# Decay factors in PSUM for three linear-attention scans, and a new order of transfers in attention

## The edit

In the gated stage ScalarE writes the decay over the product of x and the key weights in PSUM, in bank 2 for even chunks and bank 0 for odd ones, after it has made k from it; the product of chunk c+1 now waits until chunk c-1 is scanned. In the other two stages VectorE copies the constant decays once to one column of PSUM, and the scan broadcasts that. The norm's transposes and the full v move to other banks; in the lightning stage v shares bank 1 with the gate. In attention, SyncE issues all transfers of maxima; the stores and stacks of chunks 2 and 3 are issued after the maxima of steps 1 and 3 have landed, and the plan may also place unread products in the banks of the scores.

```diff
--- before.py
+++ after.py
@@ -239,11 +239,13 @@
                 ready = [w for w in can if can[w][0] <= pe]
                 what = min(ready, key=lambda w: can[w][1]) if ready else min(can, key=lambda w: can[w])
 
-                while can[what][0] - pe > 0.25 and free <= pe:
+                n = GH * su + sj
+                bank_free = n < GH * NU and (n < 3 or exp_end[n - 3] + 0.06 <= pe) if n < 3 or len(exp_end) > n - 3 else False
+                while can[what][0] - pe > 0.25 and (free <= pe or bank_free):
                     if not whole:
                         pe, whole = max(pe, *row) + SWITCH, True
                     pe += FILL / 2400 + 0.01
-                    plan.append(("fill", slots))
+                    plan.append(("fill", slots) if free <= pe else ("fill scores", n))
                 pe = max(pe, can[what][0])
                 if what in ("max", "scores") and whole:
                     pe += SWITCH
@@ -641,7 +643,6 @@
                 max_link = sem("a_max_link")
                 max_split = sem("a_max_split")
                 max_set = [sem(f"a_max_set{j}") for j in range(GH)]
-                EARLY = 4
                 st_ready = sem("a_st_ready")
                 exp_done = sem("a_exp_done")
                 pv_done = sem("a_pv_done")
@@ -663,11 +664,14 @@
                     @block.sync
                     def _(sp):
                         stack(sp, 1)
-                        for c in (2, 3):
-                            store(sp, c)
-                            stack(sp, c)
-                        for k in range(EARLY, NS):
+                        for k in range(NS):
                             set_maxima(sp, k)
+                            if k in (1, 3):
+                                c = (k + 3) // 2
+                                for j in range(GH):
+                                    sp.wait_ge(max_set[j], 16 * (k + 1))
+                                store(sp, c)
+                                stack(sp, c)
                         for j in range(GH):
                             sp.wait_ge(max_set[j], 16 * NS)
                         sp.wait_ge(loaded, 16 * LOADS)
@@ -809,9 +813,16 @@
                                 pe.wait_ge(ring_read, m - 1)
                             nc.tensor.matmul(ps[:, RB + 2 * (m % 2), 0:320], identb[:], cstb[:, 0:320], start=True, stop=True)
 
+                        def fill_scores(n):
+                            if n >= ST:
+                                pe.wait_ge(exp_done, n - ST + 1)
+                            nc.tensor.matmul(ps[:, n % ST, 0:320], identb[:], cstb[:, 0:320], start=True, stop=True)
+
                         for what, n, *j in PLAN:
                             if what == "fill":
                                 fill(n)
+                            if what == "fill scores":
+                                fill_scores(n)
                             if what == "max":
                                 scores_for_max(n)
                             if what == "scores":
@@ -840,8 +851,6 @@
                                 act.wait_ge(st_ready, GH * n + j[0] + 1)
                                 nc.scalar.activation(probs[:, n % 2, j[0], off:CH], ps[:, (GH * n + j[0]) % ST, off:CH],
                                                      ACT.Exp, scale=float(HD) ** -0.5).then_inc(exp_done, 1)
-                            if what == "turn max" and n < EARLY:
-                                set_maxima(act, n)
                             if what == "values":
                                 k = UNIT[n][0]
                                 if n + 1 == u0[k + 1]:
@@ -1009,7 +1018,6 @@
             q = take(2 * CH).rearrange("p (b t) -> p b t", b=2)
             k = take(2 * CH).rearrange("p (b t) -> p b t", b=2)
             spare = take(2 * CH)
-            dec = spare.rearrange("p (b t) -> p b t", b=2)
             upd = take(2 * CH)
             SB, ZB = HD + 4, HD
             LAG = 4
@@ -1023,7 +1031,7 @@
             g1 = low_rank[0:HD, :].rearrange("p (b t) -> p b t", b=2)
 
             UB = 4
-            upd = [half[:, i * CH:(i + 1) * CH] for half in (upd, low_rank if kind == "gated" else spare) for i in (0, 1)]
+            upd = [half[:, i * CH:(i + 1) * CH] for half in (upd, spare) for i in (0, 1)]
             negb = take(1)
             VB = 4
             vd = take(VB * CH).rearrange("p (b t) -> p b t", b=VB)
@@ -1037,7 +1045,10 @@
             v_full_out = sem(name + "_v_full_out")
             v_stored = sem(name + "_v_stored")
             v_loaded = [sem(f"{name}_v_loaded{b}") for b in range(VB)]
-            norm = Norm(name, x, xn, NT, 1e-5)
+            norm = Norm(name, x, xn, NT, 1e-5, banks=(1, 7))
+
+            decay_set = sem(name + "_decay_set")
+            decay_bank = (2, 0) if kind == "gated" else (0, 0)
             rep_ready = sem(name + "_rep_ready")
             negb_ready = sem(name + "_negb_ready")
             kq_ready = sem(name + "_kq_ready")
@@ -1119,6 +1130,10 @@
                             dve.wait_ge(scanned, n - UB + 1)
                         nc.vector.tensor_tensor(upd[n % UB], v_in, k[:, n // HD % 2, :], ALU.mult).then_inc(upd_ready, 1)
 
+                    if kind != "gated":
+                        column = C_RET if kind == "retention" else C_LT
+                        nc.vector.tensor_copy(ps[:, 0, 0:1], cst[:, column:column + 1]).then_inc(decay_set, 1)
+                        dve.wait_ge(decay_set, 1)
                     update(0)
                     for n in range(NC * HD):
                         c = n // HD
@@ -1129,8 +1144,7 @@
                             dve.wait_ge(z_ready, n - SB + 1)
                         if c >= 1:
                             dve.wait_ge(scanned, n - HD + 1)
-                        a = dec[:, c % 2, :] if kind == "gated" else \
-                            cst[:, C_RET if kind == "retention" else C_LT:][:, 0:1].to_broadcast([P, CH])
+                        a = ps[:, decay_bank[c % 2], :] if kind == "gated" else ps[:, 0, 0:1].to_broadcast([P, CH])
                         nc.vector.tensor_tensor_scan(
                             out=state[:, n % SB, :], data0=a, data1=upd[n % UB],
                             initial=0.0 if c == 0 else state[:, (n - HD) % SB, CH - 1:CH],
@@ -1155,12 +1169,12 @@
                         act.wait_ge(kq_ready, 2 * c + 1)
                         if c >= 2:
                             act.wait_ge(z_ready, (c - 1) * HD)
-                        pk = ps[:, 2, :]
+                        pk = ps[:, decay_bank[c % 2] if kind == "gated" else 2, :]
                         if kind == "gated":
-                            nc.scalar.activation(dec[:, c % 2, :], pk, ACT.Sigmoid, bias=col["key_b"])
                             if c == 0:
                                 act.wait_ge(negb_ready, 1)
-                            nc.scalar.activation(k[:, c % 2, :], pk, ACT.Sigmoid, bias=negb, scale=-1.0).then_inc(kq_out, 1)
+                            nc.scalar.activation(k[:, c % 2, :], pk, ACT.Sigmoid, bias=negb, scale=-1.0)
+                            nc.scalar.activation(pk, pk, ACT.Sigmoid, bias=col["key_b"]).then_inc(kq_out, 1)
                         elif kind == "retention":
                             nc.scalar.copy(k[:, c % 2, :], pk).then_inc(kq_out, 1)
                         else:
@@ -1187,7 +1201,7 @@
                             act.wait_ge(v_full_ready, c + 1)
                             if c >= 2:
                                 act.wait_ge(v_stored, 16 * (c - 1))
-                            nc.scalar.activation(v_full[:, c % 2, :], ps[:, 0, :],
+                            nc.scalar.activation(v_full[:, c % 2, :], ps[:, 1, :],
                                                  ACT.Silu if kind == "lightning" else ACT.Copy).then_inc(v_full_out, 1)
                         if e == 2 and kind == "lightning":
                             act.wait_ge(g_ready, c + 1)
@@ -1210,7 +1224,10 @@
                         for j, weight in enumerate((wk, wq)):
                             if c >= 1:
                                 pe.wait_ge(kq_out, 2 * c - 1 + j)
-                            nc.tensor.matmul(ps[:, 2 + j, :], w[weight][:], xT[:, o], start=True, stop=True).then_inc(kq_ready, 1)
+                            if c >= 2 and kind == "gated" and j == 0:
+                                pe.wait_ge(scanned, (c - 1) * HD)
+                            bank = decay_bank[c % 2] if kind == "gated" and j == 0 else 2 + j
+                            nc.tensor.matmul(ps[:, bank, :], w[weight][:], xT[:, o], start=True, stop=True).then_inc(kq_ready, 1)
 
                     def add_product(n):
 
@@ -1247,10 +1264,13 @@
                             pe.wait_ge(norm.out, NC if c == 0 else c + 2)
                             if c >= 1:
                                 pe.wait_ge(v_full_out, c)
-                            nc.tensor.matmul(ps[:, 0, :], w[wv][:], xT[:, (c + 1) * CH:(c + 2) * CH],
```

(4 more changed lines are left out.)

## The computation

```python
# the order of the stages (T = 2048 tokens, 128 features, 16 heads of 8)
x = x + attention(layernorm(x))          # causal softmax, q and k normalised
x = x + channel_mix(layernorm(x))
x = x + gated_linear(layernorm(x))       # stage "gated"
x = x + channel_mix(layernorm(x))
x = x + retention(layernorm(x))          # stage "retention"
x = x + experts(layernorm(x))            # 8 experts, top 2
x = x + lightning(layernorm(x))          # stage "lightning"
x = x + experts(layernorm(x))

# gated: k = sigmoid(x @ key_w.T + key_b), v and q from x @ vq_w.T
upd   = (1.0 - k)[..., :, None] * v[..., None, :]
decay = k[..., :, None]
kv[t] = decay[t] * kv[t-1] + upd[t]      # a scan over the tokens
h     = einsum('nthd,nthde->nthe', q, kv) @ out_w.T + out_b
# retention: the same recurrence with one constant decay per head,
#   then a norm over each head and all tokens, and Wo
# lightning: constant decay per head, silu on q, k and v,
#   a layernorm, a sigmoid gate (x @ Wg1 @ Wg2), and Wo
# attention
scores = einsum('bshd,bthd->bhst', q / sqrt(8), k), masked above the diagonal
out    = softmax(scores) @ v, then W_out
```

## The kernel as it stood

| What | Value |
|---|---|
| measured, median of 3 | 1269.7 us |
| profiled execution, its own time | 1268.4 us |
| its span | 1266.7 us |
| TensorE busy | 989.5 us (78%) |
| VectorE busy | 873.5 us (69%) |
| ScalarE busy | 511.3 us (40%) |
| GpSimd busy | 479.7 us (38%) |
| mean granted TensorE clock | 0.871 of full speed |
| 96 scans, line 1134 | 124.0 us for 64, 60.6 us for 32 |

### One profiled run, no edit

How to read it: one execution, slowest core, us unless ns; L and a number is a source line. 1 busy time by engine, 2 the same in 40 slices (tenths; PEclk the granted TensorE clock), 3 DMA queues, 4 the chain that set the end, 5 groups by cost and what they waited for, 6 DMA issues and landing times. The chain is left out here.

```text
span 1266.7 us, 17452 instructions
## 1 busy us (share of the span) xinstructions
PE 989.5 (78%) x5892; PEld 500.1 (39%) x5892; DVE 873.5 (69%) x1502; ACT 511.3 (40%) x1048; POOL 479.7 (38%) x506
## 2 busy tenths in 40 slices
PE   5477899899999999686767775399984985369994
PEld 3222222222222333544453223166661544236663
DVE  6957889898988830889878985633337997643335
ACT  5234577687877776320021101033334321113333
POOL 2311110011101112248834883146642797136662
PEclk9657889899999999789868986599996997679997
DMA  6881000000000000511001101011112110101114
GB/s 134 175 192 19 1 1 1 1 1 2 1 1 1 2 3 7 193 58 51 9 1 33 51 17 33 13 32 42 43 37 75 59 34 1 34 21 42 43 43 116
DMA packets 50204, 51.45 MB, mean 41 GB/s; under 512 B 7668, under 2 KB 39804, under 8 KB 50108
## 3 DMA queue, kind: packets, MB, share of 16 engines
q1 hardware_dynamic: 44888, 40.06, 12.4%
q0 software_dynamic: 4992, 10.23, 3.0%
q10 hardware_dynamic: 240, 0.05, 0.0%
HBM read 33.22 MB, written 16.91 MB: 40 GB/s over the span
## 5 line engine op out<-in xcount | busy, mean ns | idle before, releaser
L720 DVE TENSOR_REDUCE mpart<-ps 128x2 f32<-128x1024 f32 (+3 forms) x320 | 325.3, 1061 | 59.4 <-PE ps L771 34.2
L841 ACT ACTIVATE arena<-ps 128x512 f32<-128x512 f32 (+3 forms) x640 | 292.1, 542 | 143.2 <-PE ps L788 133.9
L788 PE MATMUL ps<-arena 51*128 51x512 bf16 (+3 forms) x640 | 182.3, 372 | 14.9 <-ACT arena L841 6.2
L1085 POOL TENSOR_TENSOR arena<-arena 128x512 f32<-128x512 f32 x96 | 148.6, 1559 | 64.9 <-DVE arena L1134 63.7
L771 PE MATMUL ps<-arena 51*128 51x512 bf16 (+3 forms) x640 | 149.9, 383 | 21.2 <-DVE mpart L720 15.7
L802 PE MATMUL ps<-arena,w 128*32 128x512 f32 (+3 forms) x1280 | 160.5, 575 | 2.9 <-ACT arena L841 2.5
L690 POOL TENSOR_SCALAR_AFFINE_SELECT arena<-arena 128x512 f32<-128x512 f32 x64 | 40.6, 634 | 313.8 <-ACT arena L841 231.3
L1669 ACT ACTIVATE arena<-ps 128x512 f32<-128x512 f32 x78 | 46.6, 597 | 219.6 <-PE ps L1732 163.4
L1579 DVE COPY arena<-ps 128x128 f32<-128x128 f32 x78 | 22.8, 292 | 154.4 <-PE ps L1722 146.5
L1134 DVE TENSOR_TENSOR_SCAN arena<-cst,arena 128x512 f32<-128x512 f32 x64 | 124.0, 1959 | 2.0 <-POOL arena L1090 2.0
L788 PEld LDWEIGHTS ps<-arena 51*128 51x128 bf16 x640 | 50.2, 95 | 174.5 <-ACT arena L841 136.4
(11 more groups left out here) (263 smaller groups left out, 1525.6 us busy)
## 6 DMA issues: line engine op xcount, KB each, us to landing
w<-in_w SPq DMA_DIRECT2D x2, 2048.0 KB, 11.4
arena<-results SPq DMA_DIRECT2D x16, 256.0 KB, 4.9
arena<-q_stack SPq DMA_DIRECT2D x8, 384.0 KB
arena<-k_stack SPq DMA_DIRECT2D x8, 384.0 KB
arena<-g_v SPq DMA_DIRECT2D x9, 256.0 KB
arena<-r_v SPq DMA_DIRECT2D x9, 256.0 KB, 3.6
arena<-l_v SPq DMA_DIRECT2D x9, 256.0 KB, 3.6
tokens<-arena SPq DMA_DIRECT2D x8, 256.0 KB, 2.4
```

Source lines behind the costliest of these rows:

```text
L720: nc.vector.tensor_reduce(out=mpart[:, 2 * pl:2 * pl + 2, t, kc], in_=ps[:, bank:bank + 2, 0:width], axis=AX.X, op=ALU.max).then_inc(ring_ ...
L788: nc.tensor.matmul(ps[:, n % ST, off:CH], rows(Ks, j % 2, 2 * g + j // 2, kt * P, (kt + 1) * P), rows(Qs, j % 2, 2 * g + j // 2, c * CH + ...
L841: nc.scalar.activation(probs[:, n % 2, j[0], off:CH], ps[:, (GH * n + j[0]) % ST, off:CH], ACT.Exp, scale=float(HD) ** -0.5).then_inc(exp_ ...
L1085: nc.gpsimd.tensor_tensor(z[:, n % ZB, :], state[:, n % SB, :], q[:, c % 2, :], ALU.mult).then_inc(z_ready, 1)
```

## Measured

New time over old: 0.931, so faster.

The changed kernel takes 1181.99 us in the median of 4 runs (1181.23 to 1184.85), against 1269.62 us before (4 runs): a ratio of 0.931, 95% interval 0.929 to 0.934. That is 87.6 us less, outside the predicted range of 1202 to 1233 us.

What follows compares the result with a forecast made beforehand. VectorE was taken to pace the linear stages, TensorE after the change; 52 us from those stages and 2 us from attention gave a forecast of 1216 us, range 1202 to 1233 us.

Steps and rivals of the forecast that it cites:

- the scan's new time: Linear stages: with the decay in PSUM, scans fall from 1.92 to about 1.21 us, VectorE shedding 23 us a stage.
- GpSimd's products would shorten too: Linear stages: GpSimd's products, 1559 ns each before, should get shorter; no size given.
- TensorE then becomes the bound: Three linear stages: TensorE sets the pace once scans shorten; with some waiting the stages take 66, 64 and 76 us.
- The floors: Linear stages: TensorE's busy time at full clock, put at 58, 57 and 71 us.
- The waiting added on top: Linear stages: some waiting left between the engines lifts 58, 57 and 71 us to 66, 64 and 76 us.
- The short waits feared from bank 1: Lightning stage: values and gate sharing bank 1 add short waits to TensorE, part of why less gain was taken there.
- the term of the sum: Three linear stages: they give back about 19, 19 and 14 us, 52 us together.
- 2 us of gain: Attention: maxima sent ahead of bulk transfers and more filled gaps give 1 to 3 us, counted as 2.
- nothing would change from 200 us on: Attention from 200 us on: VectorE or ScalarE bounds it, so no gain there.
- the held-back third block: Attention: its delayed transfer could cost 1 to 3 us; in the strongest slower case it stalls attention by 6 us.

## Looking back

### Why the prediction was right in its cause and too small in its size

**The main cause.** The decays in PSUM are worth 67.8 of the 87.6 us: the kernel before with the linear part of the change alone took 1202.5 us against 1270.3 us. A scan that reads both operands from SBUF doesn't run beside a GpSimd product or update, which reads SBUF too; the two take turns. Such a scan took 1.92 us in the median beside 512-column products of GpSimd, and 1.27 us where that product was cut to 8 columns, with nothing changed in the scan. With one operand in PSUM it takes 1.21 to 1.28 us beside the full product. Putting that single operand back into SBUF in the retention and lightning stages cost 45.2 us. There the operand is one broadcast column, and it counts like a full tile: 1.92 us in the median, as in the gated stage.

The Trainium skill ("SBUF — State Buffer", section "Who interferes with whom") says that a VectorE instruction with two SBUF inputs contends with a GpSimd instruction that reads SBUF, and that one with at most one SBUF input, outside the modes that use two ports, doesn't contend. The Trainium skill (the same page, section "SBUF: two separate sides") says that whichever of the two starts first holds the shared ports for its whole length while the other blocks. The traces agree with both: the scan that began 0.42 us into a 1.27 us product ended 1.07 us after it, and with one operand in PSUM a scan beside the product took no longer than alone.

**Right: the scan's new time.** The prediction read from the gap between the scan (1.92 us, 1.21 at best) and the update with one PSUM operand (0.67 us) that the scans would fall to about 1.21 us, and that VectorE would be busy about 56, 52 and 56 us in three windows around the loops. The scans measured 1.25 us in the mean, and VectorE 58.4, 52.4 and 57.3 us in the same windows. That GpSimd's products would shorten too was right: 1559 to 1272 ns.

**Wrong in size: "TensorE then becomes the bound", 66, 64 and 76 us.** The same windows around the loops take 62.4, 57.9 and 72.6 us, 13 us less in all than forecast. Two terms were too large, each by some 6.5 us:

- The floors. Busy time of the slow loops times their clock gave TensorE 58, 57 and 71 us; in the changed kernel it was busy for 55.3, 53.5 and 70.5 us in these windows.
- The waiting added on top, 8, 7 and 5 us. Measured it was 7.1, 4.4 and 2.1 us. The short waits feared from bank 1, which v and the gate share in the lightning stage, don't show: in that loop TensorE stood idle for 2.1 us, and 2.0 us of it was for GpSimd's products.

From first scan to last the loops take 61.2, 56.2 and 63.3 us. The step that failed is "TensorE then becomes the bound": in the gated loop VectorE stayed the busiest, 94% against TensorE's 89%, in the retention loop the two are level, 93 and 92%, and only in the lightning loop did TensorE take over, at 97%. The granted clock rose from 0.90, 0.89 and 0.96 to 1.00 in all three, while TensorE's busy share of the loops rose from 75, 76 and 83% to 89, 92 and 97%. The loops gave 65.3 us where the term of the sum was 52. The lightning loop gained least, 17.1 us: TensorE has 8.6 us of products for the gate there as well and is the first to be full, and VectorE waits 10.1 us in it for ScalarE's silu.

**Wrong in size: attention, "2 us of gain".** Both of its parts together, with the linear stages as before, brought 18.7 us (1250.8 against 1269.5 us). The step that failed was where the loose stretch lies. The prediction looked at 120 to 140 us, where VectorE is idle for 7 us, and attention had been taken to begin near 95 us. It begins at 54 us. There the kernel before had TensorE at the lower of its two levels, 1.2 GHz, from 54 to 70 us (granted clock 0.50), and for part of the time after that (0.59 to 90 us, 0.67 to 110 us). That nothing would change from 200 us on was right: in the changed kernel the row maxima of the sixth step, at about 184 us before, came 12.0 us earlier after attention's start, and at the end of attention it was 12.5 us. But VectorE or ScalarE doesn't set the pace to the end: from 400 to 504 us TensorE was busy for 94%, the other two for 45 and 73%.

- The unread products alone brought 7.9 us. With them TensorE was busy for 13.6 instead of 9.2 us of attention's first 16, and the clock was 0.76 instead of 0.50 there, and 1.00 instead of 0.93 from 160 to 200 us. The Trainium skill ("TensorE: Matmul & The Clock Gate", section "Part 1: The HAM clock gate") says that a hardware monitor sets this clock by how busy TensorE has lately been; the windows agree.
- The order of the transfers alone brought 8.6 us. The small transfers of the second step's maxima had run beside the bulk ones, and the scores that need them started 8.2 us after VectorE had copied the maxima; with the bulk held back it was 3.95 us. The one profiled execution shows 4.3 us of the gain in attention, the rest in no place that was found. A looser stretch did appear (from 90 to 110 us VectorE was busy for 11.6 us, before 16.4, with TensorE idle for 4.4 us until the maxima of the third step had landed). Whether the held-back third block made it isn't shown.

How much of the transfers' gain is the shorter wait for the transfers and how much is ScalarE's freedom from issuing them wasn't separated. In the kernel before, TensorE waited 1.61 us for these maxima and 2.05 us for an exponential that came after ScalarE's issuing.

**Sum.** Forecast 52 + 2 = 54 us; measured by single parts 67.8 + 18.7 = 86.5 us. About 13 us of the miss is the loops and 17 us is attention. The rest, some 3 us, the forecast left out: with the linear part alone, the stretches between and behind the loops are 2.8 us shorter in the trace, from a cause that wasn't looked for.

### What to carry to other kernels

Where VectorE and GpSimd work side by side on SBUF, look at the minimum and median of VectorE's operations with two SBUF operands. Two levels, 1.21 and 1.92 us here, meant that the two engines took turns, and moving one operand, even a constant column, to PSUM gave the difference back on both. When a bound falls, take the next engine's floor as a floor only: here busy time times the clock came out some 3 us too high in two loops, and so did the waiting laid on top of it. Before calling a part of a change small, find where its stage begins in the trace and read its first windows, clock included. Here small transfers beside bulk ones and a TensorE at its lower clock hid 19 us in a stage that was well filled elsewhere.

### What the runs showed that I had not expected

- The collision isn't a slowing by half but a wait: in the kernel before, each of the 89 scans that began inside a GpSimd operation ended 1.07 to 1.09 us after it, whether the scan had begun 0.03 or 1.63 us into it.
- The cost falls on whichever comes second. GpSimd's products kept their 1.27 us in the first chunk of the kernel before, where the scans paid. In the later chunks 53 of its products and updates began inside a scan. They took 2.16 to 2.19 us and ended 1.05 to 1.07 us after that scan.
- A scan with its initial value in an SBUF column takes 1.27 us, one with the constant 0.0 takes 1.21 us: in the retention loop of the changed kernel the 8 scans of the first chunk are the short ones.
- With four transfers of 3 KB issued beside bulk ones (202 GB/s from 75 to 88 us, about 2.63 MB), the scores that need them started 8.2 us after the copy of the maxima, against 3.95 us with the bulk held back.
